# A fused two-layer block on one core: VectorE forms t1 behind the next tile's first-norm moments

**Trace summary.** The page is one execution under the profiler, slowest core; times in us unless marked ns, Lnnn a source line. Parts: engine busy times, 40 slices in busy tenths (PEclk is TensorE's granted clock), DMA queues, the critical chain, the costliest instruction groups (busy, mean ns, idle before and its releaser), DMA issues. The chain is left out here.

```text
span 1644.5 us, 28932 instructions
## 1 busy us (share of the span) xinstructions
PE 1567.6 (95%) x7630; PEld 966.6 (59%) x7630; DVE 1416.1 (86%) x4709; ACT 1418.3 (86%) x2972; POOL 1363.4 (83%) x1623
## 2 busy tenths in 40 slices
PE   1799999999999999999899999999999999999997
PEld 1577777676226777767423777777677777742221
DVE  6699999887888999988798999988888888858996
ACT  2799999999778999999886999999999999967875
POOL 0799999898678999999677999998899999956776
PEclk9999999999999999999999999999999999999999
DMA  8300000000252000000045100000000000001223
GB/s 306 133 1 1 1 1 1 1 2 1 109 225 77 1 1 1 1 1 1 1 180 193 38 1 1 1 1 1 1 1 1 1 1 1 1 1 74 107 102 129
DMA packets 12495, 70.13 MB, mean 43 GB/s; under 512 B 1584, under 2 KB 2992, under 8 KB 5168
## 3 DMA queue, kind: packets, MB, share of 16 engines
q1 hardware_dynamic: 10368, 67.11, 10.7%
q10 hardware_dynamic: 1968, 1.19, 0.2%
HBM read 34.74 MB, written 33.55 MB: 42 GB/s over the span
## 5 line engine op out<-in xcount | busy, mean ns | idle before, releaser
L712 POOL TENSOR_TENSOR kk<-kk 128x512 f32<-128x512 f32 x512 | 532.7, 1040 | 57.1 <-ACT kk L599 57.0
L349 PE MATMUL bank<-kk,value_t 128*128 128x512 f32 x1024 | 523.6, 594 | 0.0
L599 ACT ACTIVATE kk<-bank,bias_kr 128x512 f32<-128x512 f32 x512 | 336.4, 681 | 3.5 <-PE bank L340 3.5
L338 PE MATMUL bank<-z_hi,wkr_hi 128*128 128x512 f32 x640 | 325.3, 508 | 1.7 <-DVE z_lo L899 1.6
L339 PE MATMUL bank<-z_hi,wkr_lo 128*128 128x512 f32 x640 | 253.0, 395 | 0.0
L340 PE MATMUL bank<-z_lo,wkr_hi 128*128 128x512 f32 x640 | 252.3, 394 | 0.0
L995 DVE RECIPROCAL rec<-bank 128x512 f32<-128x512 f32 x64 | 214.8, 3357 | 27.8 <-PE bank L292 27.3
L740 POOL TENSOR_TENSOR rstd<-moment,minus_half 128x8 f32<-128x8 f32 x124 | 203.0, 1637 | 19.9 <-DVE moment L886 19.7
L578 ACT ACTIVATE normed<-t,shift,rstd 128x128 f32<-128x128 f32 x512 | 211.8, 505 | 2.5 <-POOL shift L755 2.5
L944 DVE SCALAR_TENSOR_TENSOR bank<-th,bank 128x512 f32<-128x512 f32 x128 | 89.0, 696 | 131.4 <-PE bank L349 131.4
L296 PEld LDWEIGHTS bank<-cst,normed 128*128 128x128 f32 x1024 | 128.2, 142 | 92.7 <-issue 71.1
(11 more groups left out here) (97 smaller groups left out, 3157.1 us busy)
## 6 DMA issues: line engine op xcount, KB each, us to landing
out<-xs SPq DMA_DIRECT2D x32, 1024.0 KB, 3.9
xs<-x SPq DMA_DIRECT2D x24, 1024.0 KB, 4.8
xs<-x SPq DMA_DIRECT2D x16, 512.0 KB, 11.8
key_t<-w_key_t ACTq DMA_DIRECT2D x1, 256.0 KB, 8.2
value_t<-w_value_t ACTq DMA_DIRECT2D x1, 256.0 KB, 18.8
cst<-consts ACTq DMA_DIRECT2D x1, 135.5 KB, 10.8
row<-rows ACTq DMA_DIRECT2D x1, 128.0 KB, 4.0
qkv_t<-w_qkv_t ACTq DMA_DIRECT2D x1, 96.0 KB, 12.8
```

The source lines that it names most:

```text
L338: mm(dst, wkr_hi[:, w], z_hi[:, :], start=True, stop=False)
L349: mm(bank[5][:, :], value_t[:, piece(j)], kk[:, j * TILE:(j + 1) * TILE], start=(j == 0), stop=(j == HJ - 1)).then_inc(v_done, 1)
L599: f(kk[:, j * TILE:(j + 1) * TILE], bank[3 + j % 2][:, :], ACT.Relu, bias=bias_kr[:, j:j + 1]).then_inc(relu_ready, 1)
L712: tt(k, k, k, ALU.mult).then_inc(k_ready, 1)
```

**Timings so far.**

| what | value |
|---|---|
| median of 3 runs | 1648.46 us (1645.06 to 1649.36) |
| the profiled execution's own time | 1646.31 us |
| its span in the profile | 1644.5 us |
| TensorE busy | 1567.6 us, 95% |
| ScalarE busy | 1418.3 us, 86% |
| VectorE busy | 1416.1 us, 86% |
| GpSimd busy | 1363.4 us, 83% |
| granted TensorE clock, mean | 0.992 of full |

**Computes.**

```python
def _block(...):                      # per pixel, c = 128 channels, h = 512
    t = _ln(t, ln0_g, ln0_b)
    y1 = _ln(t, ln1_g, ln1_b)
    t = t + einsum('btc,oc->bto', sigmoid(y1) * y1, W_out)
    y2 = _ln(t, ln2_g, ln2_b)
    wht = einsum('btc,oc->bto', y2, W_whiten)
    k = square(relu(einsum('btc,hc->bth', wht, W_key)))
    kv = einsum('bth,ch->btc', k, W_value)
    r = sigmoid(einsum('btc,oc->bto', wht, W_recep))
    return t + r * kv
...
x = x + 2 * _block(_gn(x))            # layer 0, in effect
x = x + layer_1(_gn(x))               # Wq, Wk, Wv, exp, B, Wm
```

**Change tried.** t1 of a tile moves from the end of VectorE's list of one step to the next step's list, behind the first-norm moments of the tile after it. Only the tile whose t1 layer 1 needs at its start keeps the old place. The waits and the arithmetic are the same.

```diff
+        def late_t1(n):
+            return not starts_layer_1(n + 2)
...
+            def t1_of(n):
+                if 0 <= n < ALL:
+                    wait(dve, tback_done, n)
+                    wait(dve, normed_ready[2], n)
+                    wait(dve, w_done, n + 1)
+                    v.tensor_tensor(t1[:, :], bank[2][:, :], t0[n % 2][:, :], ALU.add).then_inc(t1_ready, 1)
...
                 if not behind:
                     moments(1, n2)
+                if late_t1(n3):
+                    t1_of(n3)
                 if norm_at(g, 1):
                     group_norm(*norm_at(g, 1), 1)
                 if not behind:
...
                     halves_of(1, n1, t0[n1 % 2])
-                if on(g, 2):
-                    wait(dve, tback_done, n2)
-                    wait(dve, normed_ready[2], n2)
-                    wait(dve, w_done, n2 + 1)
-                    v.tensor_tensor(t1[:, :], bank[2][:, :], t0[n2 % 2][:, :], ALU.add).then_inc(t1_ready, 1)
+                if not late_t1(n2):
+                    t1_of(n2)
                 if starts_layer_1(g):
                     low(n3)
```

**Outcome.** Change in run time: +0.5%.

The changed kernel takes 1655.45 us (median of 6 runs) against 1646.89 us for the kernel before: a ratio of 1.005, 95% interval 1.0039 to 1.0061. It is slower, by 8.56 us.

What follows compares the result with a forecast made beforehand. TensorE, busy without a gap, was taken to bound layer 0 at 9.56 us a step; gain and added order summed to 0 in steady steps, a microsecond or so either way elsewhere: 1648 us, range 1642 to 1656.

Steps and rivals of the forecast that it cites:

- The gain: First-norm moments on VectorE could end about 0.6 us earlier; GpSimd, held by its square, can use only about 0.05 us.
- The cost: Added order on VectorE: dependent neighbours lose their 0.08 us overlap, an estimated 0.2 us a step.
- The two dependent neighbours: On VectorE, moments directly after the statistics they read, and t1's statistics directly after t1: an estimated 0.1 us each.
- the overlap: VectorE's 0.57 us a step of waiting for TensorE's values product covers the added 0.2 us, leaving 0 in steady steps.
- The way to the other side: The 0.2 us delays VectorE's work after t1 and reaches TensorE in some 120 steps: 24 us more; slower had 0.19.

**Why the prediction was wrong.**

The prediction was 1648 us, no change, with 0.68 for that; 1655.45 us was measured, 0.5% slower. That lies just inside the stated 1642 to 1656 us, but the range was put around no change; slower by over 0.3% had 0.19.

The main cause: the new order lengthens VectorE's list by 0.27 us between its feed-forward product and the moments that GpSimd's power (the reciprocal deviations) waits for. This stretch lies on a loop that goes on over ScalarE's u and s to TensorE's product with W_out, and by TensorE's order to the feed-forward product two steps on, and that had 0.18 us to spare in two steps. The other 0.09 us is paid every two steps, some 0.045 us a step: 9.560 became 9.605 us. Over 123 steps that is 5.5 us; the other 3 us fall mostly on the steps around norms and layer 1, which grow by 0.11 us each, for a reason that stays open. The number that shows it is that of the kernel before with nothing but a 0.27 us delay put in front of those moments: 1655.79 us, ratio 1.0047, as the change gives. With a delay of 0.13 us it took 1646.39 us beside 1646.99, no change.

Point by point:

- That TensorE bounds the steps at 9.56 us was right for the kernel before. That no other wait shows as a gap was read as room, and there was little: s, which TensorE multiplies by W_out, ended 0.18 us ahead of its weight load. A load that waits comes 0.11 us behind its operand, so 0.07 us of that was free, and 0.11 us more until the late load spreads the eight products of the group. In the changed kernel TensorE still shows no gap, and the eight take 1.08 to 1.10 us for 1.05. How near a chain comes to the busy engine has to be read from the chain, not from that engine's busy share.
- The gain was rightly put at nothing: the moments of the first norm end earlier, and GpSimd is held by its square. ScalarE's wait for the shift went from 10.1 to 8.4 us in 20 steps, 0.09 us a step where at most 0.05 was put, and the time did not follow.
- The cost was named and a little small. The two dependent neighbours were put at 0.1 us each, 0.2 us in all; they measured 0.12 and 0.09, and with what followed 0.27 us. At 0.2 us the loop would have had 18.94 + 0.20 = 19.14 us against 19.12: the reserve would have been used up, at a cost of 0.01 us a step, some 1 us in all. With that size "no change" would have come true by the luck of the 0.18 us, and not because the wait covers the delay.
- The step that failed is the overlap: the sentence that VectorE's 0.57 us of waiting for TensorE covers the added order. That wait stands ahead of the feed-forward product, once a step. Work added behind the product cannot use it before the moments are out; it pushes the moments, GpSimd's power (waits for them 5.2 us in 20 steps, 2.8 before), u and s. Only after the moments does the list catch up, in a wait that shrank from 11.3 to 6.9 us. A reserve covers a delay only if it lies between the delay and the next hand-over.
- The way to the other side had the right kind of path, with 24 us for a delay paid in full in each step. About a third of that came, 8.56 us, because the loop spans two steps and had a reserve: in an even step (19.21 - 19.12) / 2 = 0.045 us of the 0.27 us is paid. The low half of the last norm's result, which VectorE makes after t1's statistics and which it named too, has no part: the 0.27 us delay put behind it, so that it kept its time, cost the same.
- A later t1 as such costs nothing. With t1 late and the finished tile's statistics moved into VectorE's wait, the feed-forward product is 8.03 us ahead of u, for 8.71 in the changed kernel, and the kernel takes 1644.92 us, ratio 0.9991 to the kernel before.

The Trainium skill, page "VectorE: DVE Perf Modes", section "The DRAIN you can't avoid", says that in a chain of VectorE copies a semaphore after each costs nothing extra. That was not tested here, and these rows do not contradict it: the statistics of t0 signal a semaphore in both kernels. What they price is the next instruction's wait for that signal: an independent successor starts 0.08 us before its predecessor's end (t1 at 305.60 in the kernel before, the statistics end at 305.68), a dependent one 0.03 us after it (the moments at 306.70 in the changed kernel, the statistics end at 306.67).

**What to carry to other kernels.**

Before putting two instructions in a new order on an engine, count which neighbours become dependent, and follow what comes after them to the next engine: an idle time helps only if it lies between the added delay and that hand-over. A bounding engine without gaps says nothing of how close other loops are; look for the operand that arrives last in front of it, and how much later it could arrive. To test a delay on VectorE while GpSimd works, use an instruction with one SBUF input, or the test measures the two engines' hold on each other.

**What the runs showed of the hardware.**

- An addition of two SBUF operands on VectorE, 64 columns wide, took 0.21 us with no GpSimd square running and 1.09 us (median of 118 steps) when it began inside one; the one of 448 columns that began 0.05 us earlier than the square stretched that from 1.04 to 1.46 us. Statistics of one operand, 0.21 and 0.34 us for 64 and 192 columns, took the same inside a square.
- A weight load that waited for its operand began 0.11 us behind the operand's end. A group of eight products kept its length while its first load was 0.12 to 0.22 us ahead of the first product (the kernel before, and that with the 0.13 us delay), and grew from 1.05 to 1.08 and 1.10 us at 0.09 and 0.06 us.
- A delay on a loop that spans two steps was paid by halves: 0.09 us over the reserve came as steps of 9.56 and 9.65 us in one stretch of the changed kernel and as 9.60 us each in another.
- TensorE's step without a gap was not quite its shortest: with the 0.13 us delay, and s just in time for its weight load, the step was 9.548 us for 9.560. Why was not tried.
